# Four expert units in every step of a gated cross-attention and expert kernel, in place of four and three in turn

**Profile.** The page is one execution under the profiler, slowest core; times in us unless marked ns, Lnnn a source line. Parts: engine busy times, 40 slices in busy tenths (PEclk is TensorE's granted clock), DMA queues, the critical chain, the costliest instruction groups (busy, mean ns, idle before and its releaser), DMA issues.

```text
span 381.0 us, 7475 instructions
## 1 busy us (share of the span) xinstructions
PE 363.5 (95%) x2092; PEld 304.6 (80%) x2092; DVE 297.3 (78%) x1090; ACT 214.0 (56%) x598; POOL 227.1 (60%) x285
## 2 busy tenths in 40 slices
PE   7569799999999999999999999999999999999996
PEld 6457578888888888888888888888888888888884
DVE  2558899999876899887776778996676998776676
ACT  3747556555655666566466556754656557544350
POOL 2345544947574657647565646829645667556584
PEclk9859999999999999999999999999999999999999
DMA  6965623334323324332333332332423222100000
GB/s 190 261 170 172 199 81 106 120 106 115 124 88 109 116 78 127 93 120 95 107 105 91 94 122 83 112 112 79 140 65 114 88 90 75 61 26 28 26 28 28
DMA packets 29016, 39.48 MB, mean 104 GB/s; under 512 B 2832, under 2 KB 24848, under 8 KB 28976
## 3 DMA queue, kind: packets, MB, share of 16 engines
q1 hardware_dynamic: 28688, 38.74, 34.3%
q10 hardware_dynamic: 288, 0.28, 0.2%
HBM read 31.67 MB, written 3.67 MB: 93 GB/s over the span
## 4 chain that ended last, share of the span: by engine, by line
PE 84%; DVE 5%; DMA 3%; issue 3%; ACT 2%; POOL 1%; SPq 1%; DVEq 0%; ACTq 0%; POOLq 0%
PE bank_m L364 40%; PE bank_q L364 10%; PE bank_h L420 10%; PE bank_s L431 9%; PE bank_q L467 6%; DMA wqv<-in_W_qv 3%; PE bank_t L488 3%; PE bank_t L440 2%; PE bank_t L402 2%; PE bank_er L411 1%; DVE xt L617 1%; PE bank_er L445 1%; POOL wexp_lo L809 1%; DVE h L705 1%; DVE hc_junk L744 1%
## 5 line engine op out<-in xcount | busy, mean ns | idle before, releaser
L507 ACT ACTIVATE o_act<-bank_m,w 128x256 f32<-128x256 f32 x162 | 67.9, 470 | 58.3 <-PE bank_m L364 58.0
L364 PE MATMUL bank_m<-wexp_hi,hT_hi 128*128 128x512 f32 x224 | 91.3, 408 | 0.0
L364 PE MATMUL bank_m<-wexp_lo,hT_hi 128*128 128x512 f32 x224 | 88.5, 395 | 0.0
L364 PE MATMUL bank_m<-wexp_hi,hT_lo 128*128 128x512 f32 x224 | 88.5, 395 | 0.0
L809 POOL TENSOR_TENSOR f_lo<-f,f_hi 128x224 fp32r<-128x224 f32 x32 | 21.7, 677 | 56.1 <-ACT f_hi L590 56.1
L431 PE MATMUL bank_s<-cT,qT 128*112 128x375 f32 x128 | 47.4, 493 | 7.6 <-issue 6.0
L364 PEld LDWEIGHTS bank_m<-wexp_lo,hT_hi 128*128 128x128 f32 x224 | 42.1, 188 | 10.2
L420 PE MATMUL bank_h<-aT,c_in 125*128 125x112 f32 x384 | 48.1, 275 | 0.8 <-DMA c_in<-in_ctx 0.8
L364 PEld LDWEIGHTS bank_m<-wexp_hi,hT_hi 128*128 128x128 f32 x224 | 42.2, 188 | 7.5
L364 PEld LDWEIGHTS bank_m<-wexp_hi,hT_lo 128*128 128x128 f32 x224 | 42.3, 189 | 7.3
L420 PEld LDWEIGHTS bank_h<-aT,c_in 125*128 125x128 f32 x384 | 45.4, 192 | 1.0 <-ACT aT L544 1.0
(11 more groups left out here) (93 smaller groups left out, 835.8 us busy)
## 6 DMA issues: line engine op xcount, KB each, us to landing
cT<-in_ctx_t SPq DMA_DIRECT2D x32, 375.0 KB, 3.9
c_in<-in_ctx SPq DMA_DIRECT2D x32, 375.0 KB
x_in<-in_x SPq DMA_DIRECT2D x32, 112.0 KB, 2.3
out_x<-xt SPq DMA_DIRECT2D x28, 128.0 KB, 3.1
wexp<-in_We SPq DMA_DIRECT2D x8, 256.0 KB, 4.5
wqv<-in_W_qv SPq DMA_DIRECT2D x1, 1024.0 KB, 12.9
xt<-x SPq DMA_DIRECT2D x8, 112.0 KB, 2.2
xt<-x SPq DMA_DIRECT2D x8, 96.0 KB, 2.1
```

What stands on the lines that cost most here:

```text
L364: mm = pe.matmul(dst, lhs[a], rhs[b], start=first and n == 0, stop=last and n == 2)
L507: ins = act.activation(o_act[t % 2][:, 2 * (u - 1) + j, :], bank_m[n % 3][:, j * D:(j + 1) * D], ACT.Copy, scale=w8[:, t, 2 * u + j:2 * u ...
```

**Timings so far.**

| | before |
|---|---|
| time, median of 3 | 384.16 us |
| the profiled execution's own time | 382.76 us |
| its span | 381.0 us |
| PE busy | 363.5 us (95%) |
| DVE busy | 297.3 us (78%) |
| ACT busy | 214.0 us (56%) |
| POOL busy | 227.1 us (60%) |
| share of the chain that ended last on PE | 84% |
| mean granted clock of PE | 0.987 |

**Reference program.**

```python
def _L0_xattn_ref(encoder_hc, decoder_hq, w_sim, b_sim, W_qv, b_qv):   # hc = layernorm(x), hq = context
    d = encoder_hc.shape[-1]
    w1, w2, w3 = (w_sim[:d], w_sim[d:2 * d], w_sim[2 * d:])
    Sim = (encoder_hc @ w1)[:, :, None] + (decoder_hq @ w2)[:, None, :] \
        + jnp.einsum('bid,bjd->bij', encoder_hc * w3, decoder_hq) + b_sim[0]
    A = jax.nn.softmax(Sim, axis=2)
    hq_hat = jnp.einsum('bij,bjd->bid', A, decoder_hq)
    Batt = jax.nn.softmax(jnp.max(Sim, axis=2), axis=1)
    hc_bar = jnp.einsum('bi,bid->bd', Batt, encoder_hc)[:, None, :]
    hc_hat = jnp.broadcast_to(hc_bar, encoder_hc.shape)
    feats = jnp.concatenate([encoder_hc, hq_hat, encoder_hc * hq_hat, encoder_hc * hc_hat], axis=-1)
    return feats @ W_qv + b_qv

def _L0_ffn_ref(x, Wg, We):                     # 8 experts, each 256 x 256
    logits = jnp.einsum('btd,de->bte', x, Wg)
    gate = jax.nn.softmax(logits, axis=-1)
    top_val, top_idx = jax.lax.top_k(gate, 2)
    top_w = top_val / (jnp.sum(top_val, axis=-1, keepdims=True) + 1e-09)
    x_experts = jnp.einsum('btd,edm->btem', x, We)
    x_sel = jnp.take_along_axis(x_experts, top_idx[..., None], axis=2)
    return jnp.sum(x_sel * top_w[..., None], axis=2)

x = x + tanh(g_xattn[0]) * _L0_xattn_ref(_layernorm(x), ctx_1024, ...)
x = x + tanh(g_ffn[0]) * _L0_ffn_ref(_layernorm(x), Wg, We)
```

**Modification.** In the loop that fills `units_of`, the largest number of units of a step below 32 was 4 in even and 3 in odd steps; it is 4 in all of them. Nothing else differs.

```diff
         step = max(step, gated + 1)
-        while len(units_of[step]) >= (4 - step % 2 if step < B else 8 if step < LAST else UNITS * NT):
+        while len(units_of[step]) >= (4 if step < B else 8 if step < LAST else UNITS * NT):
             step += 1
         units_of[step].append((t, u))
```

**After the run.** Run time went up by 0.76%.

| | before | after |
|---|---|---|
| time, median of 11 | 383.80 us | 386.73 us |
| ratio, 95% interval | | 1.0076 (1.0051 to 1.0101) |
| span of the profiled execution | 381.0 us | 384.9 us |
| PE busy | 363.5 us | 366.2 us |
| DVE busy | 297.3 us | 289.4 us |

A forecast was written before the change was run, and what follows sets the result against it. The prediction took the matrix engine to bound the kernel where the change acts, so only idle time could change. Stalls of 1.2 + 1.2 + 0.8 + 0.4 = 3.6 us gave 387.8 us, range 385.4 to 390.4.

The forecast's parts named there:

- the four terms: Stalls forecast around the emptied steps: 1.2 us each for 12 and 28, 0.8 for 7, 0.4 for 21; sum 3.6 us.
- That TensorE sets the time there, and that only idle time can change: From 59.9 to 370 us waits run on the matrix engine almost unbroken; units and products stay the same, idle time can change.
- A step without units lasts 6.07 us and the bank is wanted after 7.33 us: Empty steps: 6.07 us of matrix work; the matrix engine wants bank_t for the next transposes after 6.07 + 1.26 = 7.33 us.
- 1.2 us each for steps 12 and 28: Transposes after steps 12 and 28 wait for VectorE's gate logits read, 8.80 us into step 12: up to 1.5, taken 1.2.
- 0.8 us more for step 7: After step 7, whose read ended 8.73 us after its start, losing its unit adds 0.8 us of wait.
- the old wait: End of step 7 before the change: weight loads for the transposes stood still 0.64 us until VectorE's read ended.
- 0.4 us for step 21: Step 21, odd and lighter, adds 0.4 us of stall when left without units.
- Some tenths more at the transposes of h after such a step: After an empty step, late VectorE may add some tenths of a us at the transposes of h.
- The way to the other side: VectorE enters empty steps early enough, reads end in time, step 7's wait goes: about 384.0 us; within 0.2% had chance 0.10.

**Why the prediction was right, and which of its steps were off.**

The forecast was 387.8 us, 3.6 us above the 384.16 us known then, in a range of 385.4 to 390.4; measured were 386.73 us, 2.93 us above 383.80. The main cause is the one forecast: four steps are left without expert units, two of them, 12 and 28, then hold less TensorE work than VectorE needs time, and TensorE stands still before the next step's transposes until VectorE has read the gate logits in the same bank. In the trace this wait is new, 1.12 and 1.11 us. With nothing but VectorE's batch statistics moved out of these two steps the kernel took 384.54 us, ratio 1.0007 (0.9975 to 1.0038) to the kernel before, and the waits were gone. The sum of the four terms was too high: of the 3.6 us, two terms were a little too small and two far too large, so that part of the errors cancelled.

Point by point, where a loss is the length of the emptied step and the next one, against the kernel before less 1.40 us for each unit that went elsewhere:

- **That TensorE sets the time there, and that only idle time can change.** Right. From step 6 to step 31 both kernels do 84 units; the kernel before took 270.02 us for it and the changed one 272.66, of which TensorE was idle 0.05 and 2.23 us.
- **A step without units lasts 6.07 us and the bank is wanted after 7.33 us.** Right: the empty step 7 lasted 6.07 us.
- **1.2 us each for steps 12 and 28.** Right in mechanism, and close in size: the loss was 1.34 us at step 12 and 1.35 us at step 28. Moving the statistics took 2.41 us off the stretch, 1.2 us for each of the two. That VectorE would enter a little earlier than before was right too: in step 12 its first reduction started 1.31 instead of 1.74 us after the step's start, and its read ended 8.40 instead of 8.80 us after it. The forecast had said that no eviction lay before the read in the old step 12; one of step 11 ended there 0.40 us into the step.
- **0.8 us more for step 7.** This step failed. Before, VectorE's read ended 8.73 us after the start of step 7, and the forecast took over this lateness as VectorE's work of the step. In the changed kernel the read ended 7.18 us after the start, the table of what TensorE waited for lists no wait for it, and the next products slipped by 0.22 us, less than the 0.37 us before (the 0.64 us that the forecast read as the old wait were idle time of the weight loads). Of the 1.55 us, 0.66 were lateness that VectorE brought along from step 6, where it had evicted a unit late: its first reduction started 1.96 us after the start, and 1.30 with the change. The other 0.89 are the balance inside the step: three VectorE instructions, for `h` and twice for `hc_junk`, took 2.89 us together before and 0.94 with the change, while VectorE waited 0.66 us more for ScalarE. Each of the three began, in the kernel before, while GpSimd ran an instruction and ended 0.13 or 0.14 us after it; that GpSimd held them up is a reading of these rows, and no run here tests it. Steps 7 and 8 together took 18.04 us with four units, where they had taken 19.60 with five, so step 7 cost nothing and gained 0.16 us. The sum was too high by this term above all.
- **0.4 us for step 21.** Mis-sized: 0.12 us by the two steps together, 0.22 us by the slip of the next products. That is the floor of an empty step. VectorE's last work waits there for ScalarE's copy of the attention products, so even a VectorE that is on time reads the logits 7.18 us after the step's start, and the products behind it slip by 0.22 us.
- **Some tenths more at the transposes of h after such a step.** Not seen: no wait for `h` there in the changed kernel.
- **The way to the other side,** that VectorE would enter the empty steps early enough everywhere, came true, but for 0.22 us, for 7 and 21 and not for 12 and 28.

How much work a step must hold is not the step's affair alone. With one unit put back into 12 and 28 out of steps 11 and 27 the waits fell only to 0.8 us and the kernel took 385.42 us (385.58 with one in 7 and 21 too): TensorE came to the step 1.4 us sooner, but VectorE waited for rows that ScalarE writes after the evictions of the step before. With the unit taken from steps 10 and 26, so that 11 and 27 stayed full, the kernel took 383.38 us, ratio 1.0006 (0.9983 to 1.0029), and no wait was left. The order of units inside the full steps, the other thing that the change altered, therefore costs nothing that can be measured: with that order kept and only the statistics moved, the stretch from step 6 to 31 was 0.23 us longer than in the kernel before, about the floor of the empty steps.

**What to carry to other kernels.**

In a software pipeline whose bounding engine is fed filler work, the filler belongs where another engine needs the time: deal it out so that the step with the least filler, together with the step before it, still lasts as long as the second busiest engine needs, rather than as early as it is ready. An engine's lateness within a step must be split into its work of that step, what it brings along from the step before and how long its instructions take beside the other engines' work there, before it is carried over to another schedule. And a fixed stretch with equal work in both traces measures a small loss better than the whole time does, when the start of the kernel varies from one execution to the next.

**What the runs showed of the hardware.**

The granted clock of TensorE fell to half, from the 2.4 GHz level to the 1.2 GHz level, near the first gated tile in some executions, with the same instructions on every engine up to there. The windows of the profile show it, first of the kernel before, then of the kernel after (stretch; us, then busy time of PE, PEld, DVE, ACT and POOL with instructions; PEclk; DMA share; GB/s):

```profile
46.00:48.00 2.00, 1.96 (x9) 1.14 (x9) 1.83 (x10) 1.20 (x4) 0.80 (x2) 1.00 0.55 161
```

```profile
46.00:48.00 2.00, 2.00 (x6) 1.37 (x6) 1.76 (x8) 1.47 (x5) 0.50 (x1) 0.50 0.57 166
```

The four `bank_s` products of step 5 took 2.75 us there, where those of later steps take 1.26 at full clock. Just before step 5 TensorE waited for VectorE's `h` 1.60 us in the kernel before, where the clock stayed, and 1.81 us in the changed one, where it fell; it fell also in all four experiments' profiles, beside waits of 2.3 to 2.5 us. Whether the longer wait brings the fall about, no run here tests. Of 29 executions of the kernel before, the nine with a mean granted clock of 0.984 or more had a median of 383.1 us and twelve with 0.979 or less, the slowest execution of 388.03 us left out, one of 384.7 us. The Trainium skill, "TensorE: Matmul & The Clock Gate", section "Part 1: The HAM clock gate", states that the gate has these two levels. The traces agree, with 1.00 and 0.50 in the same stretch. The same section of the Trainium skill states that how many slow products one kernel shows at its start varies from run to run. The fall here comes later, between 42 and 48 us after the first instruction, and only some executions have it.
